# Modulation product split into four parts and interleaved with the first tiles of an adaLN and mixture-of-experts kernel

## The edit

The columns of `wmod` are reordered on the host (ca, ga, sa, cb, sb, gb) and loaded in 24 pieces of 1 MB through four buffers, all from SyncE's queue. Only the first 12 (ca, ga, sa) are multiplied ahead of the tiles; the other 12 follow two by two inside the first six iterations. Scaling, shifting and routing of the first tiles come later and partly two to an iteration (`scaled`, `routed`); six normalised tiles wait in the second weight buffer (`hb`). Statistics are taken three tiles in front, into a column of their own for each tile, and `triR` and `loR` are made by one instruction. The expert blocks start one iteration later (LAG 11, counted now from tile 0). In GpSimd's order `gather(b + 2)` now comes first in the iteration and `weights_a` last, behind `enlist` and `slots`. ScalarE and VectorE have their steps reordered around that.

```diff
-LAG = LEAD + 2
+LAG = LEAD + 3
+NZ = 6
...
+def scaled(c):
+    first = {5: (1, 2), 6: (3, 4), 7: (5, 6), 8: (7,)}
+    if c < 9:
+        return first.get(c, (0,) if c == 4 else ())
+    return (c - 1,) if c - 1 < NT else ()
+def routed(c):
+    first = {5: (0,), 6: (1, 2), 7: (3, 4), 8: (5, 6)}
+    if c < 9:
+        return first.get(c, ())
+    return (c - 2,) if c - 2 < NT else ()
+GROUPS = ((0, 0, 2048, (0, 1, 2, 3)), (8, 2048, 1024, (4, 5)),
+          (12, 3072, 2048, (0, 1, 2, 3)), (20, 5120, 1024, (4, 5)))
+NMOD = 24
+def group(n):
+    return max(g for g in range(4) if GROUPS[g][0] <= n)
+def products(c):
+    return range(12 + 2 * c, 14 + 2 * c) if c < 6 else ()
...
         pe.wait_ge(S["d_const"], 16 * NCONST)
-        mod()
-        for s in range(-1, LAG + NU):
-            u = s - LAG
+        for n in range(12):
+            mod(n)
+        for c in range(LAG + NU):
+            u = c - LAG
             b = 2 * u
             if u < 0:
-                if s + 1 < NT:
-                    before(s + 1)
-                if s >= 1:
-                    flip(s - 1, 0)
-                    logits(s - 1)
-                after(s + 1)
-                if s >= 1:
-                    rank(s - 1)
+                before(c)
+                for n in products(c):
+                    mod(n)
+                if not routed(c):
+                    after(c)
+                for i in routed(c):
+                    flip(i, 0)
+                    if i == routed(c)[0]:
+                        after(c)
+                    logits(i)
+                    rank(i)
                 if u == -1:
-                    turn(0, s)
+                    turn(0, c - 1)
                 continue
+            i = c - 2
             first_half(b)
-            if s <= NT:
-                flip(s - 1, b + 1)
-            if s + 1 < NT:
-                before(s + 1)
-            turn(b + 1, min(s, NT))
+            if i < NT:
...
+        def mod_ca_ga():
+            ve.wait_ge(S["p_mod"], 8)
...
+                sign_floor(gbH, h, ps[2 + h], S["v_pro"], 4 * h, 1 + h)
...
+        def mod_sa():
+            ve.wait_ge(S["p_mod"], 12)
             for h in range(2):
-                c = slice(h * 512, (h + 1) * 512)
-                eng.tensor_copy(sbb[:, c], ps[h][:, :]).then_inc(sem, 1)
...
+        def mod_cb_sb():
+            ve.wait_ge(S["p_mod"], 20)
+            for h in range(2):
+                d = slice(h * 512, (h + 1) * 512)
+                ts(cb1[:, d], ps[h][:, :], 1.0, None, ALU.add).then_inc(S["v_mb"], 1)
...
+        def mod_gb():
+            ve.wait_ge(S["p_mod"], NMOD)
+            for h in range(2):
+                sign_floor(gbH, h, ps[4 + h], S["v_gb"], 3 * h, 3 + h)
...
+        mod_sa()
+        for c in range(LAG + NU):
+            u = c - LAG
             b = 2 * u
-            if u >= 1:
-                finish(b - 1)
-            if u == 0:
-                ve.wait_ge(S["d_gb"], 64)
-            if u >= 0:
+            if u < 0:
+                evict(c)
+                stats2(c)
+                spread(c + 1)
+                if c == 4:
+                    mod_cb_sb()
+                for i in scaled(c)[0:1]:
+                    scale(i)
+                stats1(c + 3)
+                for i in routed(c)[0:1]:
+                    pick(i)
+                root(c)
+                for i in routed(c)[0:1]:
+                    place(i)
+                if c == 6:
+                    mod_gb()
+                for i in scaled(c)[1:]:
+                    scale(i)
+                for i in routed(c)[1:]:
+                    pick(i)
+                    place(i)
+            else:
+                if u >= 1:
+                    finish(b - 1)
+                else:
+                    ve.wait_ge(S["d_gb"], 64)
                 gates(b)
-            if s <= NT:
-                ve.wait_ge(S["v_rs"], 2 * (s + 2))
-            if -1 <= s < NT - 1:
-                spread(s + 1)
-                ve.wait_ge(S["v_xm"], 3 * (s + 2))
-            if s + 2 < NT:
-                stats1(s + 2)
-            if 0 <= s < NT:
...
-                    scale(s)
-            else:
-                if s < NT:
-                    scale(s)
+                for i in scaled(c):
+                    scale(i)
+                if c + 1 < NT:
+                    spread(c + 1)
+                if c + 3 < NT:
+                    stats1(c + 3)
+                if c < NT:
+                    evict(c)
+                    stats2(c)
                 finish(b)
-                if s <= NT:
-                    pick(s - 1)
+                if c < NT:
+                    root(c)
+                for i in routed(c):
+                    pick(i)
                 gates(b + 1)
-            if LEAD <= s <= NT:
-                place(s - 1)
-                choose(s - LEAD)
-            if s == NT + 1:
+                for i in routed(c):
+                    place(i)
+            if LEAD - 1 in routed(c) or c > LEAD + 1 and routed(c):
+                choose(c - 2 - LEAD + 1)
+            if c == NT + 2:
                 n = schedule()
                 assert n == SCHED
...
             b = 2 * u
             if u < 0:
-                sqrt(s)
-                if s >= 1:
-                    copies(s - 1)
-                if s >= 0:
-                    norm(s)
-                if s >= 1:
-                    expo(s - 1)
+                for i in routed(c)[0:1]:
+                    copies(i)
+                sqrt(c)
+                norm(c)
+                for i in routed(c)[0:1]:
+                    expo(i)
+                if c == 6:
+                    ac.wait_ge(S["p_mod"], NMOD)
+                    ac.wait_ge(S["v_pro"], 10)
+                    magnitudes(1)
+                for i in routed(c)[1:]:
+                    copies(i)
+                    expo(i)
             else:
-                if s <= NT:
-                    copies(s - 1)
-                if s < NT:
-                    sqrt(s)
+                for i in routed(c):
+                    copies(i)
                 hcopies(b + 1)
-                if s < NT:
-                    norm(s)
                 gate0(b + 1)
-                if s <= NT:
-                    expo(s - 1)
+                if c < NT:
+                    sqrt(c)
+                    norm(c)
+                for i in routed(c):
+                    expo(i)
             if u >= -1:
                 hcopies(b + 2)
                 gate0(b + 2)
...
             if l >= 2:
                 po.wait_ge(S["p_mA"], last(l - 2) + 1)
+            elif l == 1:
+                po.wait_ge(S["p_tr"], 2 * NZ)
+                for r in range(3):
+                    po.wait_ge(S["d_hs%d" % r], 16 * (NZ // 3))
             else:
-                po.wait_ge(S["p_mod"], 2 * KC)
+                po.wait_ge(S["p_mod"], NMOD)
             eng.indirect_dma_start(
...
-        for s in range(-1, LAG + NU):
-            u = s - LAG
+        for c in range(LAG + NU):
+            u = c - LAG
             b = 2 * u
-            if s + 2 < NT:
-                base(s + 2)
+            if u >= -1:
+                gather(b + 2)
+            if c + 1 < NT:
+                base(c + 1)
             if u >= 1:
                 put(b - 1)
             if u >= -1:
                 weights_b(u + 1)
-                gather(b + 2)
+            if u < 0:
+                for i in scaled(c)[0:1]:
+                    shift(i)
+                for i in routed(c)[0:1]:
+                    enlist(i)
+                for i in scaled(c)[1:]:
+                    shift(i)
+                for i in routed(c)[1:]:
+                    enlist(i)
+                if u == -1:
+                    gather(b + 3)
+            else:
+                for i in scaled(c):
+                    shift(i)
                 gather(b + 3)
-            if u >= 0:
-                if s < NT:
-                    shift(s)
                 put(b)
-                weights_a(u + 2)
-            else:
-                if 2 <= s <= LEAD:
-                    enlist(s - 2)
-                if s >= 0:
-                    shift(s)
-            if LEAD <= s <= NT:
-                enlist(s - 1)
+                for i in routed(c):
+                    enlist(i)
             if u >= -2:
                 slots(b + 4)
                 slots(b + 5)
-            if -2 <= u < 0:
                 weights_a(u + 2)
...
             eng.dma_start(out=h1s[i * 128:(i + 1) * 128, :],
-                          in_=h1[:, s * D:(s + 1) * D]).then_inc(S["d_hs%d" % s], 16)
+                          in_=hb(i)).then_inc(S["d_hs%d" % (i % 3)], 16)
+        def wm_load(n):
+            first, col, width, banks = GROUPS[group(n)]
+            r = n % 4
+            if n >= 4:
+                sp.wait_ge(S["p_mod"], n - 3)
+            m = 2048 // width
+            k = (n - first) * m
+            eng.dma_start(out=wsl[:, r * 2048:(r + 1) * 2048].rearrange("p (m w) -> p m w", m=m),
```

(194 more changed lines are left out.)

120 lines of the change are left out of this document (47 added, 73 removed).

## The program it belongs to

```python
mod = (_silu(c) @ wmod).reshape(16, 6, 1, 1024)
sa, ca, ga, sb, cb, gb = (mod[:, i] for i in range(6))
ga = (2 * (ga >= 0) - 1) * jnp.maximum(jnp.abs(ga), 0.25)
gb = (2 * (gb >= 0) - 1) * jnp.maximum(jnp.abs(gb), 0.25)
h = _layernorm(x) * (1 + ca) + sa          # x: (16, 2048, 1024)
x = x + ga * causal_mean(h)                # softmax of zeros under a causal mask
h = _layernorm(x) * (1 + cb) + sb
# 8 experts of 1024 x 1024 with bias, top 2 of a softmax router
x = x + gb * sum_e(comb[:, e] * (h @ expert_w[e].T + expert_b[e]))
```

## The kernel as it stood

| what | value |
|---|---|
| time, median of 3 (lowest to highest) | 1624.73 us (1623.17 to 1644.1) |
| profiled execution: time / span of its slowest core | 1619.9 / 1618.1 us |
| spans of the 8 cores | 1583.8 to 1618.1 us |
| busy: PE / DVE / ACT / POOL | 1408.8 / 683.3 / 327.3 / 609.2 us |
| chain that ended last | PE 53%, DMA 29%, DVE 6%, issue 6%, POOL 3% |
| of it: `DMA hG<-h1s,lt` / `DMA slots<-vals,posI` / `DMA wsl<-wmod` | 19% / 6% / 3% |
| DMA: bytes moved, mean rate | 306.38 MB, 189 GB/s |
| last modulation products, 12 records, in the chain | 113.13 to 120.23 us |
| first `spread` of a tile (`xm`), start | 131.06 us |
| GpSimd's idle time before the fetches of list entries | 263.0 us, 250.6 of it put to `DMA slots<-vals,posI` |

### One profiled run, no edit

How to read it: one execution, slowest core, us unless ns; L and a number is a source line. 1 busy time by engine, 2 the same in 40 slices (tenths; PEclk the granted TensorE clock), 3 DMA queues, 4 the chain that set the end, 5 groups by cost and what they waited for, 6 DMA issues and landing times.

```text
span 1618.1 us, 14477 instructions; the slowest of 8 cores (1583.8 to 1618.1 us)
## 1 busy us (share of the span) xinstructions
PE 1408.8 (87%) x4120; PEld 701.0 (43%) x4120; DVE 683.3 (42%) x1740; ACT 327.3 (20%) x475; POOL 609.2 (38%) x437
## 2 busy tenths in 40 slices
PE   5895676598989989798999998989899999899996
PEld 2332344254445444444444444545454444444442
DVE  0107876354455445354454455544333322222221
ACT  0001333222222222221222222212211111111110
POOL 0011554434344443434344434353332434244331
PEclk9897766699999999899999999989999999999998
DMA  7773343767777667676776776676767786767262
GB/s 238 229 259 117 99 110 95 241 200 194 223 208 223 196 207 206 185 224 190 220 202 214 201 228 195 199 200 207 239 177 216 218 255 146 204 139 224 29 177 39
DMA packets 55294, 306.38 MB, mean 189 GB/s; under 512 B 14368, under 2 KB 14496, under 8 KB 44704
## 3 DMA queue, kind: packets, MB, share of 16 engines
q0 software_dynamic: 38016, 226.81, 49.9%
q1 hardware_dynamic: 15472, 60.82, 11.9%
q10 hardware_dynamic: 1728, 17.83, 3.4%
HBM read 297.94 MB, written 72.00 MB: 229 GB/s over the span
## 4 chain that ended last, share of the span: by engine, by line
PE 53%; DMA 29%; DVE 6%; issue 6%; POOL 3%; ACT 1%; DVEq 0%; POOLq 0%; ACTq 0%; SPq 0%
PE ps L271 39%; DMA hG<-h1s,lt 19%; DMA slots<-vals,posI 6%; PE ps L204 4%; PE ps L264 3%; PE ps L213 3%; DMA wsl<-wmod 3%; PE ps L245 2%; DVE xm L419 2%; DMA lt<-slots,rowsI 1%; PE ps L222 1%; PE ps L235 1%; POOL out L846 1%; POOL wsl L820 1%; POOL slots L770 1%
## 5 line engine op out<-in xcount | busy, mean ns | idle before, releaser
L271 PE MATMUL ps<-wsl,hT 128*128 128x512 f32 x2272 | 1015.2, 604 | 0.9 <-ACT hT L693 0.9
L271 PEld LDWEIGHTS ps<-wsl,hT 128*128 128x128 f32 x2272 | 434.2, 195 | 513.6 <-issue 513.6
L573 DVE TENSOR_TENSOR yb<-ps,wsl 128x512 f32<-128x512 f32 x142 | 98.0, 691 | 529.8 <-PE ps L271 529.1
L846 POOL DMA_INDIRECT out<-yb,lt x71 | 133.0, 1873 | 254.7 <-DVE yb L579 215.5
L693 ACT COPY hT<-ps 128x512 f32<-128x512 f32 x142 | 77.4, 587 | 555.0 <-PE ps L264 555.0
L788 POOL DMA_INDIRECT lt<-slots,rowsI x71 | 78.8, 1109 | 263.0 <-DMA slots<-vals,posI 250.6
L264 PE MATMUL ps<-cst,hG 128*128 128x128 f32 x568 | 84.6, 298 | 105.2 <-DMA hG<-h1s,lt 103.4
L757 POOL TENSOR_TENSOR xb<-xt,bbc 128x1024 f32<-128x1024 f32 x32 | 83.7, 2615 | 132.3 <-DMA xt<-x 112.2
L264 PEld LDWEIGHTS ps<-cst,hG 128*128 128x128 f32 x568 | 71.9, 154 | 132.4 <-issue 132.4
L820 POOL DMA_INDIRECT wsl<-WA,widx x46 | 46.8, 1017 | 211.2 <-DVE widx L508 193.6
L213 PE MATMUL ps<-xm,triR 128*128 128x512 f32 x128 | 78.4, 745 | 47.7 <-DVE xm L419 47.4
(11 more groups left out here) (97 smaller groups left out, 858.5 us busy)
## 6 DMA issues: line engine op xcount, KB each, us to landing
wsl<-wmod ACTq DMA_DIRECT2D x11, 1536.0 KB, 8.8
xt<-x SPq DMA_DIRECT2D x32, 512.0 KB, 6.2
out<-x SPq DMA_DIRECT2D x32, 512.0 KB, 4.9
h1s<-h SPq DMA_DIRECT2D x32, 512.0 KB, 10.2
wsl<-wmod SPq DMA_DIRECT2D x5, 1536.0 KB, 10.2
lt<-slots,rowsI POOLq DMA_INDIRECT x71, 3.4
hG<-h1s,lt POOLq DMA_INDIRECT x71
out<-yb,lt POOLq DMA_INDIRECT x71
```

The source lines that it names most:

```text
L271: return mm(bank(j, og)[:, :], hT[:, s * D + k * 128: s * D + (k + 1) * 128], wsl[:, w * WS + k * D + og * 512: w * WS + k * D + og * 512 ...
L573: tt(yb[:, o:o + 512], bank(j, og)[:, :], wsl[:, w * WS + 8 * D + og * 512: w * WS + 8 * D + og * 512 + 512], ALU.add).then_inc(sem, 1)
L846: eng.indirect_dma_start(out=out[:, :], out_offset=token(j), in_=yb[:, (j % 3) * D:(j % 3 + 1) * D], in_offset=None, compute_op=ALU.add).t ...
```

## A guess before measuring

Bounds: `wmod` loads, then VectorE, GpSimd and ScalarE in turns until the first expert choice, then TensorE's products and `hG` waits. Gains of 50, 8 and 35 us sum to 93, taken as 80: 1545 us, range 1510 to 1588.

## Measured

Run time went down by 9.0%.

| what | before | after |
|---|---|---|
| time, median (lowest to highest), 4 executions each | 1630.45 us (1623.17 to 1644.1) | 1494.42 us (1478.5 to 1544.62) |
| profiled execution: time / span of its slowest core | 1619.9 / 1618.1 us | 1490.6 / 1488.6 us |
| first expert product, mean of 8 cores | 303.8 us | 252.4 us |
| TensorE's wait for `hG`, mean of 8 cores | 95.1 us | 28.4 us |

The ratio is 0.910, 95% interval 0.897 to 0.923. Medians are of all executions; every ratio, and every single time and wait given for the experiments, leaves out executions (and, in a profile, cores) of a die that ran at a lower clock.

What follows compares the result with a forecast made beforehand.

Steps and rivals of the forecast that it cites:

- The start: Up to the first expert product: 50 us gained to the first choice of an expert, 8 more from the first gather.
- Eviction of the first tile: Before the first tile: 12 MB of weights, 2 MB of rows, about 1 MB else, some 65 us; eviction starts near 70.
- The first six iterations: First tiles share the bus with 12 MB of weights and 6 MB of rows: 72 us, to about 142.
- The three iterations with two routed tiles: After the first six iterations: about 15 us of VectorE work and waits, 19 us each, to 200; first choice near 220.
- The first gather: Before the first expert product: with only 2 MB ahead of it, 11 us instead of 19.14, so 8 more gained.
- the expert stage's term: Expert stage: TensorE waits 103.4 us for `hG`, 87 besides the longest; 35 us of it go.
- a fuller bus: Whole kernel: since the bus is fuller and slips will occur, the summed gain of 93 us is taken as 80.
- The mechanism: Expert stage: scatter, list and row gather no longer queue behind fresh weights, so 35 us of `hG` waits go.
- The way to the other side: Low TensorE clock in mixed iterations and serialised rerouted tiles give 30 us back; `hG` waits become weight waits: about 1625 us.

## Review

### Why the predicted gain was too small: 1545 us, range 1510 to 1588, against 1494.42

The main cause of the measured gain is the order in which GpSimd issues its DMAs in the expert iterations. Put into the kernel before by itself it took 1602.51 us to 1511.42 (ratio 0.940, 0.933 to 0.947), two thirds of what the whole change gives (0.910). With the old places of the row gather and of the first part of the weights put back into the changed kernel, only 0.971 is left. The two ratios multiply to 0.913, so the order of issues and the rest hardly touch each other.

**The start was forecast well in sum, and partly by luck.** The prediction said that the first expert product would come 58 us sooner (50 to the first choice of an expert, 8 between that and the product). On core 5 it came 56.5 us sooner, 250.8 instead of 307.3: 45 to the choice and 11.5 behind it. Inside that sum:
- Eviction of the first tile was expected near 70 us and began at 71.9. The working does not give it: 15 MB at 259 GB/s are 58 us, not 65. By 66 us the queues had moved 18.7 MB, at 283 GB/s.
- The first six iterations were to end at 142 us, bound by DMA at 259 GB/s; they ended at 130. All loads together ran at 277 GB/s in them and TensorE was busy for 64.00 of 64 us at full clock. TensorE set the end there, not the DMA.
- The three iterations with two routed tiles were to take 19 us each. They took 27, 23 and 22 (eviction to eviction), since the second tile's router steps run in series: six waits of TensorE for the router's choice, 22.5 us. This ate what the six iterations had won: the first choice came at 226 us instead of the 220 forecast.
- The first gather was to take 11 us instead of 19. It took 7.6.
- The first product, mean of the cores, moved from 303.8 us to 297.3 by the order of issues alone, and to 275.0 with everything but the interleaving, which takes it to 252.4 (248.8 in a second profile). So the interleaving is worth 23 to 26 us of the start. The 22 us from 297.3 to 275.0 are the faster loads, the statistics taken three tiles in front, the late and doubled routing and the rest of the change together, which no run takes apart.

**The step that failed is the size of the expert stage's term.** The prediction saw 87 us of waits for gathered rows, said "I expect that 35 of it go", and then took 13 us off the whole for a fuller bus. Measured on core 5, the stage lost 91.5 us: 67.7 us of TensorE's idle time and 23.8 us of busy time. With the order alone, against the kernel before measured beside it, about 85 of the 91 us fall in this stage.
- *A share of the wait was the wrong measure.* What has to fit is a path that comes back in every iteration: from the router's last product of a tile, over the scatter of its list entries, the fetch of the list and the gather of the rows, to TensorE's transposition of these rows. TensorE has 35.4 us of own work meanwhile. Before, the path took 42.2 us in the iteration read, and TensorE waited 2.95 and 3.58 us within it; with only the order changed it was done in 35.4 us and there was no wait. Over 18 iterations of the stage read in this way on core 5 it was 40 to 49 us before, and over 20 with the new order 35 to 40. A path that is short enough ends the whole wait, not a share of it: the mean over the cores fell from 95 us to 15.
- *A term was missing.* The same 3598 records took 1208.2 us of TensorE before and 1181.9 with only the order changed, as the granted clock rose from 0.96 to 0.99 of its full 2.4 GHz. Taking short waits out of a busy stage also speeded up the work between them; with the gather alone late the waits were back and the clock was 0.95 to 0.98. The page "TensorE: Matmul & The Clock Gate" of the Trainium skill says in Part 1 that a low clock is the resting state and that activity lifts it to the full one; the rows here agree, the clock rising where the idle time fell from 102.5 to 32.1 us.
- *The 13 us for a fuller bus have no counterpart.* The stage moved about the same bytes before and after, 253 and 256 MB, in less time: the rate rose from 193 to 210 GB/s because the stage was shorter.

**The mechanism was half right.** The prediction named three transfers that would no longer queue behind fresh weights: scatter, list and gather. The scatter did not get faster: 11.8 us from the last issue to the next list fetch before, 13.0 with only the order new. Of the 6.8 us by which the path became shorter, 4.2 lie between list fetch and gather (8.0 us, now 3.8), where an addition, a `put` and 2.5 MB of weights had been issued in between. Now it is the 2 MB of `weights_a`, so that the gather still follows fresh weights: with the new order alone it landed at most 14.4 us after its issue, against 15.7 before. Another 2.6 us lie in the earlier issue of the scatter (6.8 us behind the router's last product, now 4.2); the slower scatter and the quicker gather cancel. The first 2 MB of an iteration's weights (`weights_a`) can be issued only when VectorE has chosen the next expert, and they stood ahead of the scatter: GpSimd waited 193.6 us for that choice in 23 waits on core 5 before, and not once ahead of the weights with the new order. The prediction did not have this wait. How much of the gain it makes, and how much the bytes of the weights, no run takes apart.

Both places of the new order are needed. With the gather late the list came quickly (5.5 us from the scatter's issue) and the gather slowly (18.5 us, right behind 2.5 MB of weights). With the weights early the gather was quick (4.8 us), but the scatter was issued only 18.3 us behind the router's last product and took 15.9 us, and the path was 42.5 us again; GpSimd's own round of issues and waits took 39.2 us there, more than TensorE's 35.4. In both the waits for rows came back, to means of 66 and 62 us, from 28 in the changed kernel and 17 in its second profile. The page "DMA: Bandwidth & Descriptors" of the Trainium skill, section "Two DMAs through the same engine are not ordered", says that descriptors of one queue of a DMA engine start in order; 4.8 us with nothing large just ahead and 18.5 us behind `weights_b` agree with that. Why the scatter of the new order still takes 13 us is open.

**The way to the other side came in one part of three.** It wanted TensorE at its low clock in the first six iterations, a serial routing of the tiles that were moved, and waits for weights. The clock was 1.00 in the six iterations, and no wait for an expert's weights is in the list. The routing did run in series: the three double iterations took 72 us instead of 57.

### What to carry to other kernels

When an engine waits a few microseconds for the same load in each iteration, write down the whole path of that load, issue by issue, from the last work of that engine that it depends on, beside the work that the engine has meanwhile. A path that becomes as short as this work ends the whole wait, and the clock may add to the gain. Small transfers on which the next step hangs go ahead of large ones that have a whole iteration of slack, and so ahead of what these large ones wait for, at every link of the path and not just at the last one. A reorder that costs nothing should be tried alone before a restructuring is credited with it.

### What the runs showed of the hardware

- One queue kept up with two. While the 24 MB of `wmod` came in loads of 1 MB from SyncE alone, all traffic of the core ran at 267 to 300 GB/s in the stretches read (224 in the first 15 us); with loads of 1.5 MB from ScalarE and SyncE at 238 to 259. Piece size, number in flight and queue changed together, so no run says which of them did it. It agrees with the Trainium skill, "DMA: Bandwidth & Descriptors", section "Issuing engines are not separate DMA queues": all queues end on the same 16 engines.
- The granted clock of TensorE over a stage of 1200 to 1300 us moved from 0.96 to 0.99 when its idle share fell from 7.8% to 2.6%, and the same matmul records then took 26 us less, a quarter of what the stage won on core 5.
- A gather of 0.5 MB took 4.8 us from its issue to the transposition where no large transfer had been issued just ahead of it, 7.6 us behind a load of 2 MB at the first expert block, and 15.7 to 18.5 us right behind a load of 2.5 MB in the iterations.
